# Linear attention: keys and values of all tiles first, then gates, queries and outputs by pairs of tiles

## The diff under test

The loop over tiles projects to keys and values only, so the weights of the gates land later, with those of queries and outputs. Gates, queries, attention products, lengths, turnings and output projections are each made for a pair of tiles (256 tokens), in an order in which gates and queries lie between the attention products. The lengths are computed for each pair, so ACT loads the table of the square root twice and that of Silu once more in between. The product of the down weights with their scale, and the low part of half of the gate and up weights, go from POOL to DVE, and the low part of the down weights comes last on POOL. The outputs of the last two pairs are turned and projected after `turn_first`. On DVE the squares, gating and lengths of the last pair follow the additions of the first two pairs. 18 filler transposes are put ahead of `turn_first`.

The core of the diff; helpers that only change from a tile to a pair, and most removed lines, are left out.

```diff
-        WARM_UP, BETWEEN_TURNS, AT_WEIGHTS = 16, 5, 8
+        WARM_UP, BETWEEN_TURNS, AT_WEIGHTS, AT_LAST_PAIR = 16, 5, 8, 18
         turn = L.banks[0:2]
-        ku_b = L.banks[2:4]
-        v_b = L.banks[4:6]
-        o_b = L.banks[2:6]
+        k_b, v_b = L.banks[2:4], L.banks[4:6]
         kv_b = L.banks[6:8]
-
-        out_of = lambda t: o_b[t][:, 0:D] if t < HALF else L.ffn_out(t - HALF)
-        halves = [range(0, HALF), range(HALF, TPB)]
-        of_half = lambda f: slice(f * HALF * HA, (f + 1) * HALF * HA)
+        u_b = L.banks[2:4]
+        q_b = L.banks[0:2]
+        o_b = L.banks[4:6]
+        ot_b = L.banks[2:4]
+        out_of = lambda t: L.ffn_out(t % HALF)
+        tokens = lambda p: slice(p * 2 * P, (p + 1) * 2 * P)
+        tiles = lambda p: slice(2 * p, 2 * p + 2)
+        heads_of = lambda p: slice(2 * p * HA, (2 * p + 2) * HA)
+        by_tile = lambda bank: bank.rearrange("p (t d) -> p t d", d=D)
+        turned_of = lambda p: ot_b[p % 2].rearrange("p (t k n) -> p t k n", t=2, n=P)
...
-            for part, name, loaded in zip((K, U, V), ("wk_t", "wu_t", "wv_t"), kuv_loaded):
+            for part, name, loaded in zip((K, V), ("wk_t", "wv_t"), kv_loaded):
                 sp.dma_start(w_raw[:, :, part], kd(name)).then_inc(loaded, 16)
             for i in range(2, len(groups)):
                 load_x(i)
-            sp.dma_start(w_raw[:, :, Q], kd("wq_t")).then_inc(qo_loaded, 16)
-            sp.dma_start(w_raw[:, :, O], kd("wo_t")).then_inc(qo_loaded, 16)
-
-            pairs = gu[:, :, 0:2 * FT * P].rearrange("p k (t g n) -> p k t g n", g=2, n=P)
+            for part, name in ((U, "wu_t"), (Q, "wq_t"), (O, "wo_t")):
+                sp.dma_start(w_raw[:, :, part], kd(name)).then_inc(uqo_loaded, 16)
...
+            for i, part in enumerate((U, Q, O)):
+                pool.wait_ge(w_hi_done, 3 + i)
+                nc.gpsimd.tensor_tensor(w_lo[:, :, part], w_raw[:, :, part], w_hi[:, :, part], ALU.subtract
+                                        ).then_inc(w_lo_done, 1)
+            pool.wait_ge(gu_hi_done, 1)
+            nc.gpsimd.tensor_tensor(L.gu_lo[:, 0, :], gu[:, 0, :], L.gu_hi[:, 0, :], ALU.subtract).then_inc(gu_lo_done, 1)
...
+            scale_outputs(0)
+            scale_outputs(1)
+            scale_outputs(2)
             inverse_deviation(L, pool, norm, pairs[0], TPB + 2, len(groups) + 1)
             nc.gpsimd.tensor_scalar(minus_mean[:, :], L.mv[:, first, 0], -1.0, None, ALU.mult).then_inc(mean_negated, 1)
             pool.wait_ge(mean_negated, 1)
             pool.wait_ge(norm.rstd, len(groups) + 1)
             nc.gpsimd.tensor_tensor(shift[:, :], minus_mean[:, :], L.rstd[:, first], ALU.mult).then_inc(shift_done, 1)
             inverse_deviation(L, pool, norm, pairs[1], TPB + 4, len(groups) + 2)
+            scale_outputs(3)
+            pool.wait_ge(norm.out, TPB + len(pairs[1]))
+            pool.wait_ge(dn_hi_done, 1)
+            nc.gpsimd.tensor_tensor(L.dn_lo[:, :, :], dn_scaled[:, :, :], L.dn_hi[:, :, :], ALU.subtract
+                                    ).then_inc(dn_lo_done, 1)
...
             for t in range(TPB):
-                if t >= 1 and t + 1 < TPB:
+                if t + 1 in (2, *range(4, TPB)):
                     turned_lo(t + 1)
-                dve.wait_ge(kuv_done, t + 1)
+                dve.wait_ge(proj_done, t + 1)
                 nc.vector.tensor_copy(v[:, t, :], v_b[t % 2][:, 0:D]).then_inc(v_copied, 1)
+                if t == 1:
+                    turned_lo(3)
                 if t + 2 < len(groups):
                     x_normalise(t + 2)
...
+            def add(p):
+                dve.wait_ge(out_done, 2 * p + 2)
+                x = L.x[:, 2 * p * D:(2 * p + 2) * D]
+                nc.vector.tensor_tensor(x, x, L.banks[6 + p], ALU.add).then_inc(x_added, 1)
...
+            dve.wait_ge(dn_loaded, 16 * 4)
+            nc.vector.tensor_tensor(dn_scaled[:, :, :], dn[:, :, :],
+                                    dn_s[:, :].unsqueeze(1).to_broadcast([P, FT + 1, D]), ALU.mult).then_inc(dn_done, 1)
+            head_squares(0)
+            dve.wait_ge(gu_hi_done, KD)
+            nc.vector.tensor_tensor(L.gu_lo[:, 1, :], gu[:, 1, :], L.gu_hi[:, 1, :], ALU.subtract).then_inc(gu_lo_done, 1)
+            gated(0)
+            gated(1)
+            head_squares(1)
...
+            invert_lengths(1)
+            gated(2)
             output_lo(0)
+            head_squares(2)
             output_lo(1)
...
+            invert_lengths(2)
             add(0)
+            ffn_statistics(0)
+            add(1)
+            ffn_statistics(1)
+            head_squares(3)
+            gated(3)
+            invert_lengths(3)
+            normalise(L, dve, norm, pairs[1], pairs[1][0], len(groups) + 2)
             output_lo(2)
...
             output_lo(3)
...
+                act.wait_ge(proj_done, t + 1)
+                nc.scalar.activation(k[:, t, :], k_b[t % 2][:, 0:D], ACT.Relu, scale=0.25).then_inc(k_copied, 1)
+                if t in (3, 4, 5):
+                    act.wait_ge(uqo_loaded, 16 * 3)
+                    round_weights((U, Q, O)[t - 3])
...
+                    gate_up_hi(0)
...
+            query_out(0)
+            gate_up_hi(1)
+            gate(0)
+            query_out(1)
+            squares(0)
+            squares(1)
+            gate(1)
+            table_of(ACT.Sqrt, 18)
             lengths(0)
...
+            query_out(2)
+            lengths(1)
+            table_of(ACT.Silu, 19)
+            gate(2)
+            gate(3)
+            squares(2)
+            output_hi(0)
             output_hi(1)
...
+            table_of(ACT.Sqrt, 20)
+            lengths(2)
+            query_out(3)
+            squares(3)
+            output_hi(2)
+            lengths(3)
             act.wait_ge(shift_done, 1)
             for t in pairs[0]:
                 nc.scalar.activation(L.xn[:, t, :], L.tile(t), ACT.Identity, bias=shift[:, t:t + 1],
                                      scale=L.rstd[:, t:t + 1]).then_inc(xn_done, 1)
+            act.wait_ge(dn_done, 1)
+            nc.scalar.activation(L.dn_hi[:, :, :], dn_scaled[:, :, :], ACT.Copy).then_inc(dn_hi_done, 1)
+            output_hi(3)
...
-                    for dst, part in ((ku_b[t % 2], KU), (v_b[t % 2][:, 0:D], V)):
+                    for dst, part in ((k_b[t % 2], K), (v_b[t % 2], V)):
                         if n == 0 and t == 0:
...
+            def gates(p):
+                pe.wait_ge(w_lo_done, 1)
+                if p >= 2:
+                    pe.wait_ge(u_copied, p - 1)
+                for i in range(2):
+                    at = slice((2 * p + i) * P, (2 * p + i + 1) * P)
+                    terms = [(x[:, kk, at], w[:, kk, U]) for x, w in ((xt_hi, w_hi), (xt_hi, w_lo), (xt_lo, w_hi))
+                             for kk in range(KD)]
+                    for n, (x, w) in enumerate(terms):
+                        mm = nc.tensor.matmul(u_b[p % 2][:, i * D:(i + 1) * D], x, w, start=(n == 0 and i == 0),
+                                              stop=(n == len(terms) - 1 and i == 1))
...
+            def queries(p):
+                pe.wait_ge(w_lo_done, 2)
+                if p >= 2:
+                    pe.wait_ge(q_copied, p - 1)
+                else:
+                    pe.wait_ge(xt_lo_done, TPB)
                 for kk in range(KD):
...
+                    dims = slice(Q.start + kk * P, Q.start + (kk + 1) * P)
+                    terms = [(w[:, kk2, dims], x[:, kk2, tokens(p)]) for kk2 in range(KD)
+                             for w, x in ((w_hi, xt_hi), (w_lo, xt_hi), (w_hi, xt_lo))]
+                    for n, (w, x) in enumerate(terms):
...
+            def attend(p):
+                pe.wait_ge(q_copied, p + 1)
+                if p == 0:
+                    pe.wait_ge(kv_masked, KD)
+                if p >= 2:
+                    pe.wait_ge(ou_done, p - 1)
+                    pe.wait_ge(o_squared, p - 1)
+                for i in range(2):
+                    t = 2 * p + i
+                    for kk in range(KD):
+                        mm = nc.tensor.matmul(o_b[p % 2][:, i * D + kk * P:i * D + (kk + 1) * P],
+                                              q_t[:, kk, t * P:(t + 1) * P], kv[:, kk, :], start=True, stop=True)
                 mm.then_inc(o_done, 1)
...
+            def project_out(p):
+                pe.wait_ge(ot_hi_done, p + 1)
+                if p == 0:
+                    pe.wait_ge(w_lo_done, 3)
+                if p >= 2:
+                    pe.wait_ge(x_added, p - 1)
                 for n, (o, w) in enumerate(((ot_hi, w_hi), (ot_hi, w_lo), (ot_lo, w_hi))):
                     if n == 2:
...
+                        pe.wait_ge(ot_lo_done, p + 1)
+                    for i in range(2):
+                        for kk in range(KD):
+                            mm = nc.tensor.matmul(out_of(2 * p + i), o[:, p % 2, i, kk, :], w[:, kk, O],
```

(157 more changed lines are left out.)

175 lines of the change are left out of this document (56 added, 119 removed).

## The program it belongs to

```python
x = x + attn_a(layernorm(x), wq, wk, wv, wu, wo)      # x: (2, 1024, 256)
x = x + ffn(layernorm(x))                             # 256 -> 704 -> 256
x = x + attn_b(layernorm(x))                          # latent attention, 16 heads
x = x + ffn(layernorm(x))

def attn_a(x):
    Q = relu(proj(wq)) / 4; K = relu(proj(wk)) / 4; V = proj(wv); U = silu(proj(wu))
    KV = einsum('bhld,bhle->bhde', K, V)              # sum over all tokens
    O = einsum('bhld,bhde->bhle', Q, KV)
    O = srms_norm(O) * U                              # by the length of each head's 16 numbers
    return O @ wo.T
```

## Baseline

| | before |
|---|---|
| device time, median of 3 runs | 218.28 us |
| the profiled execution: its own time | 218.08 us |
| the profiled execution: span of its slowest core | 216.3 us |
| PE / PEld busy | 95% / 82% |
| DVE / ACT / POOL busy | 70% / 59% / 45% |
| granted clock of TensorE, mean of the core | 0.999 |
| first matmul of the first FFN | 52.56 us |

### Profiler output for the unedited kernel

One profiled execution on the slowest core, in us unless ns is written; L12 is line 12 of the kernel. 1 busy time (PEld: TensorE's weight loads), 2 busy tenths in 40 slices (PEclk: granted clock), 3 DMA queues, 4 the chain that ended last, 5 costly groups with the idle time before them and its releaser, 6 DMA issues.

```text
span 216.3 us, 4694 instructions; the slowest of 8 cores (214.8 to 216.3 us)
## 1 busy us (share of the span) xinstructions
PE 205.0 (95%) x1736; PEld 177.9 (82%) x1736; DVE 150.7 (70%) x395; ACT 126.7 (59%) x238; POOL 96.7 (45%) x155
## 2 busy tenths in 40 slices
PE   6899999898999999999999998999999999999894
PEld 6688988587888988889786687898988886899893
DVE  3475313896578365667779988999999889864453
ACT  2437675546434332326366589899999997642351
POOL 4148797452020000810365759888888772002000
PEclk9999999999999999999999999999999999999999
DMA  5998982979000000000000009999999999700001
GB/s 134 255 293 188 213 196 50 284 217 280 3 0 0 0 3 0 0 0 5 0 0 3 0 0 221 171 235 170 239 165 209 187 163 261 139 3 2 0 3 48
DMA packets 69144, 23.47 MB, mean 108 GB/s; under 512 B 58752, under 2 KB 69120, under 8 KB 69120
## 3 DMA queue, kind: packets, MB, share of 16 engines
q1 hardware_dynamic: 69120, 23.16, 51.5%
HBM read 11.36 MB, written 0.26 MB: 54 GB/s over the span
## 4 chain that ended last, share of the span: by engine, by line
PE 71%; DMA 10%; DVE 9%; ACT 4%; SPq 2%; issue 2%; POOL 0%; POOLq 0%; DVEq 0%; ACTq 0%
PE pair L1027 14%; PE pair L1740 8%; PE pair L607 8%; PE one L1776 7%; PE one L1042 6%; DMA b_p_lo<-wide 5%; PE pair L1161 4%; DMA w_raw<-in_wv_t 3%; PE pair L1843 3%; PE pair L576 3%; DMA ln_xn<-wide 2%; PE pair L1725 2%; PE pair L1691 2%; PE one L1170 2%; PE one L616 2%
## 5 line engine op out<-in xcount | busy, mean ns | idle before, releaser
L1740 PE MATMUL pair<-b_kq 128*128 128x512 f32 x120 | 32.3, 405 | 1.3 <-DVE wide L1460 0.9
L201 POOL TENSOR_TENSOR ln_var_eps<-ln_mv,eps 128x1 f32<-128x1 f32 (+3 forms) x13 | 2.6, 198 | 60.4 <-DVE ln_mv L194 60.3
L1740 PEld LDWEIGHTS pair<-b_kq 128*128 128x128 f32 x120 | 21.1, 189 | 5.7 <-issue 1.4
L1367 POOL TENSOR_TENSOR wide<-wide 128x512 f16<-128x512 f32 x14 | 16.2, 1160 | 7.1 <-ACT wide L1620 5.0
L1460 DVE TENSOR_TENSOR wide<-pair,wide 128x1024 f16<-128x1024 f32 x15 | 18.3, 1221 | 0.6 <-DMA b_p_lo<-wide 0.4
L1027 PE MATMUL pair<-f_xt_hi,gu_hi 128*128 128x512 f32 x44 | 17.6, 401 | 0.6 <-ACT f_xt_hi L974 0.6
L981 ACT ACTIVATE f_gate<-pair,gate_s 128x512 f32<-128x512 f32 (+1 forms) x12 | 8.2, 687 | 16.8 <-PE pair L1027 16.8
L1602 ACT ACTIVATE pair<-pair,b_neg_max 128x1024 f32<-128x1024 f32 x15 | 16.3, 1088 | 2.8 <-DVE b_neg_max L1442 2.7
L1027 PE MATMUL pair<-f_xt_hi,gu_lo 128*128 128x512 f32 x44 | 17.4, 396 | 0.0
L1620 ACT ACTIVATE wide<-pair 128x1024 f16<-128x1024 f32 x15 | 15.4, 1024 | 0.6 <-DMA b_p_hi<-wide 0.6
L923 DVE SCALAR_TENSOR_TENSOR f_hid<-pair,up_s,f_gate 128x512 f32<-128x512 f32 (+1 forms) x12 | 9.0, 748 | 9.5 <-ACT f_gate L981 9.4
(11 more groups left out here) (233 smaller groups left out, 617.7 us busy)
## 6 DMA issues: line engine op xcount, KB each, us to landing
wide<-in_w_proj SPq DMA_DIRECT2D x1, 2048.0 KB, 10.6
wide<-in_w_dq_nope_t SPq DMA_DIRECT2D x1, 1152.0 KB, 6.4
x_res<-in_x SPq DMA_DIRECT2D x3, 256.0 KB, 6.8
wide<-in_w_dq_nope_t SPq DMA_DIRECT2D x2, 384.0 KB, 8.7
wide<-in_gate_t SPq DMA_DIRECT2D x2, 320.0 KB, 6.1
wide<-in_up_t SPq DMA_DIRECT2D x2, 320.0 KB, 4.2
wide<-in_down_t SPq DMA_DIRECT2D x1, 640.0 KB, 4.8
w_dk<-in_w_dk_nope_t SPq DMA_DIRECT2D x1, 512.0 KB, 7.4
```

The costliest lines, as they stand in the source:

```text
L1367: nc.gpsimd.tensor_tensor(rows_lo[:, h % 2, columns(0)], probs[:, h % 2, columns(0)], rows_hi[:, h % 2, columns(0)], ALU.subtract).then_in ...
L1740: mm = nc.tensor.matmul(s_b[i][h % 2][:, a, :], q[:, h % 2, own], keys[:, a * CH:(a + 1) * CH], start=(n == 0), stop=(n == len(terms) - 1))
```

## On the chip

The kernel needs nearly the same time, 0.41% more.

The changed kernel takes 219.31 us (median of 19 runs, 218.31 to 220.17) against 218.40 us before (19 runs beside it): a ratio of 1.0041, 95% interval 1.0028 to 1.0055. It is slower by 0.9 us, where 0.8 us less was forecast; the time lies inside the stated range, on the other side of the kernel before. On this chip one die sometimes runs with a lower clock, whatever the kernel; the comparisons leave such runs out.

The account below looks back on a forecast made before the run. Matmuls bound the stretch up to the FFN's first matmul and all behind it, so only waits move: -1.5 - 2.2 + 0.5 + 2.4 = -0.8 us, giving 217.5 us, range 215.7 to 219.6.

Parts of the forecast that it names:

- Start: At the kernel's start: the first projection no longer waits for a third weight, 1.5 us less.
- The shorter loop: Loop over tiles: a quarter shorter while VectorE's work in it stays, which may cost 0.5 us at the third tile.
- Stalls of the second half: Attention's second half: nearly all of TensorE's 2.2 us idle in three five-microsecond stretches should go, 2.2 us less.
- The wait ahead of the FFN: Attention's end: PE waits for a VectorE chain of 4.2 us against about 2 us of matmuls, about 2.4 us added.
- Table loads: On ScalarE: two more table loads of 1.28 us, which should lie beside the gates.
- its way to the other side: VectorE behind at last additions, table loads delaying gates and lengths: 3 us more, 220.5 us; slower by over 1%: 0.11.

## Review

### Why the prediction was wrong

The forecast was -0.8 us, the result +0.9 us. The mechanism of the second half was right. Two terms at the start were wrong in size, and a third of the slowdown lies where the forecast had no term.

- **Start, forecast 1.5 us less, as the first projection needs two weights and not three: at most 0.8 us.** On core 1, from which the forecast read it, the second weight's rounding began at 7.68 us and the third's at 9.23. But the old kernel worked in that wait: it made two products of 512 columns at 8.63 us, 0.47 us of streaming, and went on at 9.91. The new one makes its first product at 8.65 us on core 6, where the second weight's rounding began at 7.78. 9.91 - 8.65 - 0.47 = 0.8 us. On four of the eight cores of the kernel before (2, 3, 4 and 5) there was no wait for the third weight at all, and so nothing to save.
- **The shorter loop, forecast 0.5 us lost to DVE: lost 1.3 us on core 6.** From the first product to the queries it took 17.04 us there. The loop of the kernel before on core 1, counted as if its two early products stood right ahead of 9.91, took 9.44 to 30.80 us, 21.36 us, and 15.8 us without the 5.6 us of gates. The trace shows 1.1 us of stalls up to 18.2 us, where low parts and normalised tiles come late from DVE, which itself waits for POOL's inverse deviation. (Most of the rest is 0.03 us for each tile: where nothing is waited for, a tile took 2.77 us before and 2.10 after, 0.67 less and not 0.70.) The forecast looked at the sum of DVE's work, which fits, and priced one wait; it was the order of DVE's instructions, several waits for POOL included, that the faster PE ran into. With one low part moved to POOL and the last normalising put behind tile 4's low part, 0.6 us of it came back on four cores, and nothing was lost behind it. The rest, a stall of 0.40 us ahead of tile 2's products above all, is read from the timeline and was not tested.
- **Both together, on all eight cores.** The second weight's rounding begins at 7.68 us before and 7.64 after (means), and from it to the queries it took 22.90 us before and 17.92 after: 5.0 us less, though 5.6 us of gates left. The forecast's two terms make 6.6. On the four cores that had waited for the third weight it is 5.2 us less (23.15 to 17.94), on the other four 4.8 (22.65 to 17.90).
- **Stalls of the second half, forecast 2.2 us less: right.** PE shows no wait from the queries to 45.5 us, nor at the FFN's first matmul.
- **The wait ahead of the FFN, forecast 2.4 us: right, 2.6 us.** That is PE's idle time ahead of and within the turning when the fillers are left out, on the cores that kept their clock (2.14 + 0.47 us). Leaving the fillers out did not move the turning. The wait is DVE's chain of additions, statistics, squares, gating, lengths and normalising, with POOL's chain 0.35 us behind it: with the squares and gating of the last pair cut to 16 columns, 0.9 us less of work on DVE, the FFN began only that much earlier. What hid in the estimate is that the two normalisings cost 1.39 us beside POOL's scaling, against 0.64 us when POOL waits.
- **Table loads, forecast to lie beside the gates at no cost: right.** With all three switches away, the stage was as long within 0.05 us.
- **The sum.** On the two profiled cores, -0.8 + 1.3 us in the first half and -0.1 us in the second (27.30 us against 21.76, with 5.6 us of gates) give +0.4 us at the FFN's first matmul; the means of eight cores are 52.41 and 52.87 us, +0.46. The longest span of an execution has a mean of 217.24 us (19 executions) against 216.72 (14 of the kernel before, from a later session), +0.52. That fits, but the two come from different sessions. In the later one the kernel without table switches, whose stage is as long as the changed kernel's, had 216.87 us (7 executions), 0.15 above the kernel before. So how much of the delay at the FFN arrives in the spans is known only to some tenths of a microsecond.
- **Outside the spans, no term in the forecast: 0.33 us.** The kernel's time less its longest span is 2.06 us in the mean of 19 executions of the changed kernel (2.01 to 2.17) and 1.73 us in 19 of the kernel before (1.68 to 1.77). The variants of the changed kernel have means of 1.96 to 2.07. The difference is steady and belongs to the program, but no profile shows what lies there, and no run told its cause apart. It stays open.

So the main cause of the slowdown within the spans is that taking the gates out of the loop brought the queries only 5.0 us forward, though 5.6 us of products left it. The earlier start gave nothing on half the cores and 0.8 us on the others, and the loop, which DVE's order could not feed in its first half, lost 0.9 to 1.3 us. The rest of the change, a whole reordering of the second half, exchanged 2.2 us of short waits for one of 2.6 us and so gained next to nothing.

The direction was also missed because no risk in the forecast stood for it: its way to the other side, DVE late at the last additions and slow tables that delay gates and lengths, is the one that the runs refute.

### What to carry to other kernels

When work leaves a loop that TensorE bounds, lay the order of each feeding engine against the shorter period, instruction by instruction with its waits, and not by its sum: the first tiles break first. A saved wait is worth only what the engine did not do in it, and it has to be looked up on every core: here half of them did not have it. Taking a step away and seeing the chain of waits pass through another engine at the same length, as with the table loads, is the way to tell a cost from a companion.

### What the runs showed of the hardware

- DVE's normalising of a 128x256 tile took 0.32 us as the first of two and 0.41 us as the second with POOL idle (0.64 us for both, as they overlap). Beside a POOL multiplication of 128x512 the one begun just before it took 0.32 us, and the one begun 0.07 us after it 1.16 us, so that the two cost 1.39 us; POOL's 1.06 us stayed the same. In the kernel with the squares and gating of the last pair cut, POOL was first, and then it was the first normalising that took 1.14 us and the second 0.40. The Trainium skill, in "SBUF — State Buffer", section "SBUF: two separate sides", says that GpSimd and some DVE operations take a shared pair of ports as an exclusive lock for a whole instruction; the trace agrees as far as the normalising that began behind POOL's instruction ended 0.15 us after it. That POOL began while DVE's first one still ran, for 0.15 us, does not fit a strict lock.
- A pause can cost the clock, and need not. After 1.97 us without a matmul at the start of a core (9.26 us) the granted clock was 0.57 for the next 4 us. Without the filler, PE waited 2.14 us ahead of the turning on every core. On one core the clock was then 0.95 and 0.71 in two stretches of 5 us, in all it fell on five cores, and on three it stayed at 1.00. With 18 transposes (2.13 us) in that place it stayed at 1.00 on all eight. The changed kernel has 5 of its 152 core spans at a mean clock under 0.994, with a mean of 217.4 us against 216.08 us for the others; the kernel before had 1 of 112. These are too few to say that the changed kernel is more exposed: both kernels wait for their second weight in the same way (up to 1.01 us idle in the profile before, 1.15 us after).
- A switch of ACT's table is a load of 1.28 us and a short activation of 0.20 us, 1.5 us together on ACT.
